# Four more products on constants on TensorE: two behind the transposes of the expert stage's input, two behind the gate's logits

## The chip, the cores and the metric

One program runs on the eight cores of one Trainium2 chip. The cores do not talk to each other; each computes 256 of the 2048 rows of the output. The metric is the device time of the slowest core in microseconds (us), lower is better. Cores 0 to 3 are on one die, cores 4 to 7 on the other. The data are float32, 2048 rows of 256 features, with a 2048x2048 adjacency matrix.

## What is computed

A graph layer with a residual, a Mamba block with a residual, and a mixture of eight experts, all of which see every row. Cut to what matters:

```python
x = x + relu(norm(adj + I) @ layernorm(x) @ W.T + b)
h = layernorm(x)
x1 = mamba_block(rmsnorm(h, w_rms1), ...) + h
y = rmsnorm(x1, w_rms2)                          # the expert stage starts here
g = softmax(y @ W_gate, axis=-1)                 # 8 gates per row
h_e = silu(y @ W1[e] + b1[e])                    # for e in 0..7, 512 wide
o_e = h_e @ W2[e] + b2[e]
out = x + sum_e g[:, e] * o_e + x1
```

## The kernel before

Every engine has its own list of instructions, written by hand in the order in which it runs them, and semaphores tie the lists together. TensorE's list has three parts. Until about 200 us it multiplies the adjacency matrix by the projected features (line 738), with the projections of the Mamba block between. From about 200 to 250 us the last Mamba blocks and the scan of the core's own rows run, mostly on VectorE, ScalarE and GpSimd, and TensorE waits often. From about 260 us on it multiplies the eight experts without a pause.

The change lies where the second part ends and the third begins. Two row tiles of 128 rows (TB = 2) and two halves of the 256 features (CD = 2) are handled:

- `w_out` (line 947) adds the scan's output to the output projection; `mamba_done` lets VectorE form x1 (line 1602), its squares (line 1606), the root with GpSimd (line 684) and a Newton step (lines 1331 to 1335), and the scaled rows `xm` (line 1614), which sit in the buffer xrow.
- TensorE turns `xm` by four transposes (line 973), one for each tile and half. `xm_turned` lets ScalarE (line 1287) and VectorE (line 1617) copy one half each from PSUM to `xmT` (in the buffer zw).
- Once both copies are there (`xmT_kept`, CD of them) TensorE makes the gate's logits: eight products with only eight columns each (line 1015). At the same time ScalarE rounds `xmT` to `xm_high` (line 1289) and VectorE takes the rest, `xm_low` (line 1621). They lie in shared_parts.
- Then `first_layer(0)` starts: 24 products of 128x256 elements that `matmul_split` (line 64) issues, three for each product of float32 split in a high and a low part. Two transposes of the gates (line 1024), `first_layer(1)`, four products of the bias rows (line 1031), and 336 further products of line 64 follow.

`keep_clock(n)` (line 882) issues n products of the constants `ident` and `ones`, 128x256 elements each, into the first 256 columns of PSUM bank X_ (bank 7). Nobody reads these. Before the change it is called with 23 ahead of the output projection and with 9 behind it. The granted clock of TensorE has two levels in this trace, 1.2 and 2.4 GHz (0.50 and 1.00 in the rows), beside a third of 0.81 that shows late on some cores. The products of `keep_clock` give TensorE something to do while it waits.

Bank X_ is next written by the two transposes of the gates (line 1024); the copies of `xmT` read banks 1 and 0, the logits go to bank T_ (bank 2).

Of the kernel before, what the change touches and what calls it, by code (L numbers as in the profile page):

```python
# [83 lines left out]
def build_program(force_general=False):  # L84
# [21 lines left out]
    with ctx:  # L106
# [591 lines left out]
        def _(pe):  # L698
# [180 lines left out]
            def keep_clock(n, bank=X_):  # L879

                for _ in range(n):
                    pe.matmul(ps[:, bank, 0:BL], ident[:, :], ones[:, :], start=True, stop=True,
                              skip_group_check=True)
# [86 lines left out]
            for t in range(TB):  # L970
                pe.wait_ge(xm_made, t + 1)
                for a in range(CD):
                    ins = pe.transpose(ps[:, 1 - a, t * P:(t + 1) * P],
                                       xm[:, t, a * P:(a + 1) * P], ident[:, :])
            ins.then_inc(xm_turned, 1)
            pe.wait_ge(xmT_kept, CD)
            def first_layer(e):
                at = 0 if e % 2 else I_
                if e >= 2:

                    pe.wait_ge(h_low_made, 2 * (e - 1))
                pe.wait_ge(w1_high, e + 1)
                pe.wait_ge(w1_low, e + 1)
                for m in range(CI):
                    to = ps[:, at + m // 2, (m % 2) * BL:(m % 2 + 1) * BL]
                    for a in range(CD):
                        c = slice(a * DI + m * P, a * DI + (m + 1) * P)
                        ins = matmul_split(pe, to, (weights_high(e)[:, c], weights_low(e)[:, c]),
                                           (xm_high[:, a, :], xm_low[:, a, :]), a == 0, a == CD - 1)
                    ins.then_inc(hid_done, 1)  # L990
# [22 lines left out]
            for t in range(TB):  # L1013
                for a in range(CD):
                    ins = pe.matmul(ps[:, T_, t * NE:(t + 1) * NE], xmT[:, a, t * P:(t + 1) * P],
                                    vcol(V_WG + a * NE, NE), start=(a == 0), stop=(a == CD - 1),
                                    skip_group_check=True)
            ins.then_inc(logits_done, 1)
            pe.wait_ge(x_high, 1)
            pe.wait_ge(x_low, 1)  # L1020
            first_layer(0)
# [772 lines left out]
```

## Time and profile before

| what | us |
|---|---|
| median of 3 runs | 317.24 |
| lowest and highest of them | 315.68, 317.45 |
| the profiled execution, device time | 316.88 |
| span of its slowest core (core 7), first to last instruction | 314.8 |
| spans of all eight cores | 311.2 to 314.8 |
| TensorE busy with products, core 7 | 285.1 (91%) |
| VectorE, ScalarE, GpSimd busy, core 7 | 212.9, 178.9, 122.7 |

The profiled execution's device time is 2.1 us over the span of its slowest core. The span runs from the core's first to its last instruction. All eight cores were recorded, and each has its own timeline that begins at its own first instruction; the time of the kernel is set by whichever core has the longest span. A row's granted clock is a mean over its stretch: 1.00 is 2.4 GHz, 0.50 is 1.2 GHz.

### The profile page before, as it was taken

How to read it: one execution, taken by the hardware profiler on the slowest of the kernel's cores; microseconds unless marked ns; L12 is line 12 of the kernel's file. 1: busy time of each engine (PE TensorE's matmuls, PEld its weight loads, DVE VectorE, ACT ScalarE, POOL GpSimd, SP SyncE). 2: the span in 40 equal slices, each digit the busy share in tenths (PEclk: the TensorE clock that was granted, in tenths of full speed). 3: DMA queues.
4: the chain of work that ended last, by engine and by line, in shares of the span. 5: the costliest groups of instructions: out<-in, count | busy, mean ns of one | idle time of the engine just before them, and what ended most of it. 6: DMA issues, size and time to landing. Idle time of an engine off the chain costs nothing.

```text
span 314.8 us, 5361 instructions; the slowest of 8 cores (311.2 to 314.8 us)
## 1 busy us (share of the span) xinstructions
PE 285.1 (91%) x1484; PEld 248.1 (79%) x1484; DVE 212.9 (68%) x475; ACT 178.9 (57%) x334; POOL 122.7 (39%) x161
## 2 busy tenths in 40 slices
PE   1798999989999999999999999694779979999994
PEld 0587988778988888888888888482557769999994
DVE  1689889853429284694949678887678864576652
ACT  0454412111136285786959687899887836885450
POOL 1468688861100101522406061425198129733000
PEclk9997999999999999999999999979559996999999
DMA  7999999972100040304021030300300000000001
GB/s 171 292 351 333 344 349 336 308 252 86 50 2 1 6 132 3 137 1 140 0 70 71 4 133 1 140 0 15 130 1 2 0 0 3 1 2 0 2 0 39
DMA packets 6912, 30.75 MB, mean 98 GB/s; under 512 B 856, under 2 KB 1632, under 8 KB 4704
## 3 DMA queue, kind: packets, MB, share of 16 engines
q1 hardware_dynamic: 6736, 30.13, 28.9%
q10 hardware_dynamic: 144, 0.26, 0.3%
q8 instruction: 12, 0.20, 0.2%
q14 instruction: 20, 0.16, 0.2%
HBM read 29.86 MB, written 0.52 MB: 97 GB/s over the span
## 4 chain that ended last, share of the span: by engine, by line
PE 61%; DMA 11%; SPq 9%; issue 6%; DVE 6%; ACT 5%; POOL 1%; DVEq 0%; ACTq 0%; POOLq 0%
PE ps L738 27%; PE ps L64 16%; DMA arena<-adj_t 11%; PE ps L835 8%; SPq L472 5%; PE ps L855 5%; SPq L471 3%; PE ps L875 1%; PE ps L812 1%; PE ps L887 1%; DVE shared L1366 1%; POOL arena L652 1%; DVE win L1454 1%; DVE shared L1454 1%; SPq L468 1%
## 5 line engine op out<-in xcount | busy, mean ns | idle before, releaser
L738 PE MATMUL ps<-zw,arena 128*128 128x256 f32 x512 | 116.1, 381 | 0.0
L738 PEld LDWEIGHTS ps<-zw,arena 128*128 128x128 f32 x512 | 96.1, 190 | 14.1 <-issue 1.7
L1434 DVE SCALAR_TENSOR_TENSOR ps<-shared,vec,ps 128x256 f32<-128x256 f32 x96 | 38.4, 484 | 14.7 <-ACT ps L1175 14.7
L1366 DVE TENSOR_REDUCE shared<-arena 128x256 f32<-128x2048 f32 x8 | 29.6, 3703 | 3.9 <-DMA arena<-adj_t 3.8
L596 POOL TENSOR_TENSOR arena<-arena,shared 128x1024 f32<-128x1024 f32 x6 | 14.2, 2361 | 43.2 <-ACT ps L1175 41.6
L64 PE MATMUL ps<-shared_parts,arena_parts 128*128 128x256 f32 x192 | 27.3, 303 | 0.7 <-DVE shared_parts L1621 0.7
L64 PEld LDWEIGHTS ps<-shared_parts,arena_parts 128*128 128x128 f32 x192 | 26.3, 213 | 0.8 <-issue 0.8
L835 PE MATMUL ps<-shared,win 128*128 128x256 f32 x112 | 25.3, 379 | 0.0
L64 PE MATMUL ps<-arena_parts,shared_parts 128*128 128x256 f32 x192 | 24.6, 286 | 0.0
L64 PEld LDWEIGHTS ps<-arena_parts,shared_parts 128*128 128x128 f32 x192 | 23.9, 195 | 0.3 <-issue 0.3
L835 PEld LDWEIGHTS ps<-shared,win 128*128 128x128 f32 x112 | 21.3, 190 | 2.9
L586 POOL TENSOR_TENSOR qr<-q,mhalf 128x4 f32<-128x4 f32 (+1 forms) x9 | 8.7, 971 | 36.5 <-DVE q L1398 36.5
L1267 ACT ACTIVATE ps<-ps,vec 128x256 f32<-128x256 f32 x32 | 13.0, 446 | 11.5 <-PE ps L64 11.4
L855 PE MATMUL ps<-shared,wx 128*128 128x256 f32 x64 | 16.6, 405 | 2.6 <-ACT shared L1184 2.6
L718 PE MATMUL ps<-shared 128*128 128x256 f32 x64 | 16.6, 413 | 1.1 <-DVE shared L1352 1.1
L680 POOL TENSOR_TENSOR arena_parts<-arena,arena_parts 128x1024 fp32r<-128x1024 f32 x6 | 14.3, 2392 | 8.1 <-ACT arena_parts L1254 8.1
L1071 ACT ACTIVATE zw<-zw,deg 128x256 f32<-128x256 f32 x16 | 7.2, 501 | 17.1 <-POOL deg L521 17.1
L1648 DVE TENSOR_TENSOR shared_parts<-ps,shared_parts 128x512 fp32r<-128x512 f32 x16 | 11.0, 688 | 8.3 <-ACT shared_parts L1273 8.3
L855 PEld LDWEIGHTS ps<-shared,wx 128*128 128x128 f32 x64 | 12.1, 200 | 4.8 <-issue 3.3
L1361 DVE TENSOR_REDUCE shared<-arena 128x256 f32<-128x1024 f32 x8 | 15.6, 1948 | 0.4 <-issue 0.4
L718 PEld LDWEIGHTS ps<-shared 128*128 128x128 f32 x64 | 12.9, 208 | 3.5 <-issue 1.5
L1116 ACT ACTIVATE shared<-ps,vec 128x256 f32<-128x256 f32 x14 | 5.9, 471 | 16.5 <-PE ps L812 16.5
(194 smaller groups left out, 504.7 us busy)
## 6 DMA issues: line engine op xcount, KB each, us to landing
arena<-adj_t SPq DMA_DIRECT2D x16, 1024.0 KB, 31.1
arena<-w SPq DMA_DIRECT2D x16, 512.0 KB, 4.0
xrow<-x SPq DMA_DIRECT2D x4, 512.0 KB, 8.0
win<-w_in SPq DMA_DIRECT2D x1, 1024.0 KB, 28.0
wout<-w_out SPq DMA_DIRECT2D x1, 512.0 KB, 26.4
shared<-gnn_wt ACTq DMA_DIRECT2D x1, 256.0 KB, 6.0
wx<-w_x SPq DMA_DIRECT2D x1, 256.0 KB, 25.9
shared<-w_dt SPq DMA_DIRECT2D x1, 256.0 KB, 24.3
```

Of the source, the lines that this page charges most:

```text
L64: ins = pe.matmul(to, lhs[a], rhs[b], start=start and i == 0, stop=stop and i == len(passes) - 1, skip_group_check=True)
L472: sync.dma_start(arena[b][:, HEAD:NT, :], adj_t[b, :, HEAD:NT]).then_inc(adj_tail[b], 16)
L596: pool.tensor_tensor(du(b), delta(b), u_buf[:, b % 2], ALU.mult).then_inc(du_made, 1)
L680: pool.tensor_tensor(weights_low(e)[:, 0:W1S], weights(e)[:, 0:W1S], weights_high(e)[:, 0:W1S], ALU.subtract).then_inc(w1_low, 1)
L718: ins = pe.matmul(ps[:, 4 + i % 2, t * D:(t + 1) * D], zT[:, c, at:at + P], w_gnn[:, c, :], start=(c == 0), stop=(c == CD - 1), skip_group ...
L738: ins = pe.matmul(ps[:, GNN_BANK[k], i * D:(i + 1) * D], arena[t // TB][:, j, (t % TB) * P:(t % TB + 1) * P], zw[:, j, :], start=start, st ...
L835: ins = pe.matmul(ps[:, conv_bank(b) + m // 2, (m % 2) * BL:(m % 2 + 1) * BL], win[:, c, m * P:(m + 1) * P], src[:, c, :], start=(c == 0), ...
L855: ins = pe.matmul(ps[:, xdbl_bank(b), 0:BL], wx[:, m, :], u_buf[:, b % 2, m, :], start=(m == 0), stop=(m == CI - 1), skip_group_check=True)
L1267: act.activation(hid[:, m, :], hid[:, m, :], ACT.Silu, bias=vcol(V_B1 + CI * e + m))\
L1361: dve.tensor_reduce(headsum[:, i % 2, :], arena[b][:, POOLED:HEAD, :].rearrange("p j l -> p l j"), AX, ALU.add).then_inc(heads_summed, 1)
L1366: dve.tensor_reduce(colsum[:, i % 2, 0, :], arena[b][:, HEAD:NT, :].rearrange("p j l -> p l j"), AX, ALU.add).then_inc(cols_summed, 1)
L1434: ins = dve.scalar_tensor_tensor(u, stage[:, i, j:j + BL], vcol(V_CW + TAPS * i + j), u, ALU.mult, ALU.add)
```

## The change

After the last of the four transposes, with its signal `xm_turned` as before, two products on constants are issued, ahead of the wait for the two copies. After the last of the logits' products, with its signal `logits_done` as before, two more are issued, ahead of the waits for `xm_high` and `xm_low`. No wait, no signal and no other engine's list is altered.

```diff
@@ -973,6 +973,7 @@
                     ins = pe.transpose(ps[:, 1 - a, t * P:(t + 1) * P],
                                        xm[:, t, a * P:(a + 1) * P], ident[:, :])
             ins.then_inc(xm_turned, 1)
+            keep_clock(2)
             pe.wait_ge(xmT_kept, CD)
             def first_layer(e):
                 at = 0 if e % 2 else I_
@@ -1016,6 +1017,7 @@
                                     vcol(V_WG + a * NE, NE), start=(a == 0), stop=(a == CD - 1),
                                     skip_group_check=True)
             ins.then_inc(logits_done, 1)
+            keep_clock(2)
             pe.wait_ge(x_high, 1)
             pe.wait_ge(x_low, 1)
             first_layer(0)
```

TensorE's list from the products of `keep_clock(9)` to the end of `first_layer(0)`, before and after; line numbers behind the first insertion are one higher, behind the second two. The first name in a row is what is written, the others what is read.

```order
 L882 MATMUL ps<-ones,ident 128x256 x9
 L973 MATMUL ps<-ident,xrow 128x128 x4
-L1015 MATMUL ps<-vec,zw 128x8 x4
+L882 MATMUL ps<-ones,ident 128x256 x2
+L1016 MATMUL ps<-vec,zw 128x8 x4
+L882 MATMUL ps<-ones,ident 128x256 x2
 L64 MATMUL ps<-shared_parts,arena_parts 128x256 x24
```

Nothing has moved past anything else; two pairs stand in places where TensorE's list had only a wait. In the trace each float32 product appears as two, so the nine products of `keep_clock(9)` are 18 rows there, the four products of the logits eight, and each new pair will be four.

## Rows read from the trace of the kernel before

**Rows 1.** All cores: span from first to last instruction, and mean granted TensorE clock.

```profile
core 0: 314.5 us, clock 0.964
core 1: 314.5 us, clock 0.953
core 2: 311.2 us, clock 0.973
core 3: 313.3 us, clock 0.970
core 4: 312.9 us, clock 0.963
core 5: 313.7 us, clock 0.963
core 6: 314.4 us, clock 0.970
core 7: 314.8 us, clock 0.952
```

**Rows 2.** Chain that ended last, core 7: start, duration, engine, what it wrote, line.

```profile
257.37 0.49 DVE zw L1617
...
258.68 0.70 DVE shared_parts L1621
259.38 0.35 issue
259.73 5.46 PE ps L64 x24
```

**Rows 3.** Timeline, TensorE, core 7: start, duration, instructions, in brackets idle before.

```profile
252.22 4.05 PE L882 MATMUL ps<-ones,ident 128*128 128x256 f32 x18
256.58 0.67 PE L973 MATMUL ps<-ident,xrow 128*128 128x128 f32 x4 [0.32 <-DVE xrow L1614]
258.00 1.03 PE L1015 MATMUL ps<-vec,zw 128*128 128x8 f32 x8 [0.74 <-DVE zw L1617]
259.73 5.46 PE L64 MATMUL ps<-shared_parts,arena_parts 128*128 128x256 f32 x24 [0.70 <-DVE shared_parts L1621]
...
268.56 1.13 PE L1031 MATMUL ps<-shared 8*128 8x256 f32 x4
```

**Rows 4.** Groups, TensorE, core 7, 252 to 260: busy, mean ns of one.

```profile
L882 PE MATMUL ps<-ones,ident 128*128 128x256 f32 x18 | 4.0, 379 | 0.0
L1015 PE MATMUL ps<-vec,zw 128*128 128x8 f32 x8 | 1.0, 255 | 0.7 <-DVE zw L1617 0.7
L973 PE MATMUL ps<-ident,xrow 128*128 128x128 f32 x4 | 0.7, 286 | 0.3 <-DVE xrow L1614 0.3
```

**Rows 5.** Timeline, TensorE, core 0, the same place.

```profile
260.81 1.03 PE L1015 MATMUL ps<-vec,zw 128*128 128x8 f32 x8 [0.74 <-DVE zw L1617]
262.54 3.10 PE L64 MATMUL ps<-shared_parts,arena_parts 128*128 128x256 f32 x24 [0.70 <-DVE shared_parts L1621]
...
268.65 1.13 PE L1031 MATMUL ps<-shared 8*128 8x256 f32 x4
```

**Rows 6.** Timeline, TensorE, core 1: the first layer of expert 0.

```profile
261.02 4.61 PE L64 MATMUL ps<-shared_parts,arena_parts 128*128 128x256 f32 x24 [0.70 <-DVE shared_parts L1621]
```

**Rows 7.** Timeline, TensorE, core 4: the same instructions.

```profile
259.39 4.37 PE L64 MATMUL ps<-shared_parts,arena_parts 128*128 128x256 f32 x24 [0.70 <-DVE shared_parts L1621]
```

**Rows 8.** Timeline, TensorE, core 5: the same instructions.

```profile
259.93 4.51 PE L64 MATMUL ps<-shared_parts,arena_parts 128*128 128x256 f32 x24 [0.73 <-DVE shared_parts L1621]
```

**Rows 9.** Timeline, TensorE, core 6: the same instructions.

```profile
261.94 3.10 PE L64 MATMUL ps<-shared_parts,arena_parts 128*128 128x256 f32 x24 [0.70 <-DVE shared_parts L1621]
```

**Rows 10.** Windows, core 7: length, engines' busy times, then granted clock, DMA share, GB/s.

```profile
259.00:265.00 6.00, 5.30 (x26) 5.23 (x26) 2.25 (x6) 2.40 (x5) 5.42 (x3) 0.50 0.01 4
270.00:290.00 20.00, 20.00 (x164) 20.00 (x164) 14.90 (x19) 15.42 (x28) 8.48 (x4) 0.95 0.00 1
```

**Rows 11.** Windows, core 0, with the same columns.

```profile
270.00:290.00 20.00, 20.00 (x169) 20.00 (x169) 16.24 (x19) 16.68 (x31) 11.45 (x5) 1.00 0.01 1
```

## Prediction, made before the changed kernel ran

> **What bounds the kernel now.** I read the list of cores first, because the time is that of the slowest [rows 1]: core 7 with 314.8 us, but cores 0, 1 and 6 are within 0.4 us of it, and core 2 is 3.6 us faster. All cores do the same work, so whatever differs between them is timing. The device time of this execution, 316.88 us, is 314.8 plus 2.1 us around the span; the median of the three runs, 317.24, lies 0.4 us above it.
>
> Next I read the chain of core 7 at the place of the change [rows 2]. The first layer of expert 0 (24 products of line 64) starts 0.35 us after VectorE has made `xm_low` (258.68 + 0.70 = 259.38), and from there TensorE alone is the chain. Ahead of it the chain goes through VectorE and ScalarE and not through the products of the logits. So between the transposes and the first layer TensorE has spare time; the timeline shows how much [rows 3]: 0.74 us idle between the transposes and the logits, 0.70 us between the logits and the first layer, 0.32 us ahead of the transposes.
>
> The third view is TensorE's granted clock. On core 7 it is 0.50 from 259 to 265 us [rows 10], that is 1.2 GHz instead of 2.4. The engine ran its products on constants without a pause until 256.3 and then had the three gaps with short work between. The same 24 products take 5.46 us on core 7 [rows 3] and 3.10 us on core 0 [rows 5] and core 6 [rows 9]. Cores 1, 4 and 5 show 4.61, 4.37 and 4.51 us [rows 6 to 8]. So four of the eight cores lose the full clock here, though the gaps are the same to 0.03 us on cores with and without the fall: what decides between them isn't in the kernel's own work.
>
> **What a fall costs.** On core 7 the way from the start of the first layer to the bias rows of line 1031 is 268.56 - 259.73 = 8.83 us [rows 3], on core 0 it is 268.65 - 262.54 = 6.11 us [rows 5]; the fall costs 2.72 us. On the other three I take the 24 products alone: 1.51 us on core 1, 1.27 on core 4, 1.41 on core 5, each against 3.10 [rows 5 to 8]. All of that is on the path, since TensorE doesn't pause until the end.
>
> **What the change adds.** Four calls' worth of products, of which each is two rows in the trace (line 882 with nine calls is 18 rows), so four rows in each of the two gaps. 18 of them span 4.05 us, with 379 ns for one [rows 3, 4]; their starts are thus (4.05 - 0.38) / 17 = 0.216 us apart. Four take 0.86 us of the engine and 0.90 us by the mean. That is more than the idle time of 0.74 and 0.70 us, so they don't simply vanish. But a row's idle time is counted from the modelled end of a pipelined product, and the next one can start earlier. The last transpose starts at about 257.25 - 0.29 = 256.96, those before it came about 0.13 us apart ((0.67 - 0.29) / 3), so the first added row starts at about 257.09 and the fourth is through at 257.95; the logits began at 258.00. The last row of the logits starts at about 259.03 - 0.26 = 258.77 and they come 0.11 us apart; the added ones then fill 258.88 to 259.74, and the first layer began at 259.73. By this the cost is 0.01 us. If nothing overlapped, the first pair would delay the logits by 257.25 + 0.90 - 258.00 = 0.15 us, and the second the first layer by 259.03 + 0.15 + 0.90 - 259.73 = 0.35 us. The nearest rows for two groups back to back are those of line 882 itself, which overlap, so I take a value near the lower end, **0.1 us**, on every core, and keep 0 to 0.35. A cost below nothing is not excluded for the clock, and stands in the next part; for the order of the list it is, as no wait is taken away. What hides the added work is the copy of VectorE (0.49 us) and its `xm_low` (0.70 us) with ScalarE's rounding between them [rows 2]; without that cover each pair would cost its whole 0.86 us. Behind the added products in TensorE's queue stand the waits for the copies and for `xm_high`, `xm_low`, and VectorE waits only for signals that are given ahead of them, so nobody else is held up beyond the 0.15 us of the logits. Their bank isn't read or written by others in these 3 us.
>
> **What the clock gives back.** With the pairs in place TensorE works from the last transposes to the end almost without a pause: the only gap left is the 0.32 us ahead of the transposes. The trace of before has no such case here. The rows bound it: nothing, if the clock falls as before, or the fall's whole price on each of the four cores. I take the whole, because 0.86 + 0.86 us of full-sized products replace idle time in the 3.5 us from 256.27 to 259.73 of which before only the transposes and logits were filled.
>
> **The sum, core by core.** Core 7 becomes 314.8 - 2.7 + 0.1 = 312.2, core 1 314.5 - 1.5 + 0.1 = 313.1, core 4 312.9 - 1.3 + 0.1 = 311.7, core 5 313.7 - 1.4 + 0.1 = 312.4. But core 0 and core 6 kept their clock and have nothing to win: they come to 314.6 and 314.5. They are slow for another reason, since core 0 reaches the logits 2.81 us later than core 7 (260.81 against 258.00, [rows 3, 5]), from the stages ahead, which the change doesn't touch. So the slowest core goes from 314.8 to 314.6, and this execution's time from 316.88 to 316.7 us. In an execution where the slowest core is one with a fall and late cores are fewer, the gain is larger; the two runs near 317.3 may be such. I forecast **316.6 us**, 0.3 below the profiled run and 0.6 below the median (0.2%). A measurement of this kernel can tell about 0.5% from no change, 1.6 us, so this is no change that shows. What is worth about 1.7 us on half of the cores ((2.7 + 1.5 + 1.3 + 1.4) / 4) is worth little in the slowest of eight.
>
> **Rival 1: cores with the fall set the time in most executions.** Two of the three runs lie above the profiled one, at 317.24 and up to 317.45. If the slowest core in them was late and fell as well, the change takes off the fall's smaller price, 1.3 to 1.5 us, or up to 2.7, until the next core without a fall is last. From 317.24 that gives 315.0 to 315.9, about 315.4. For it: core 7 is the slowest here and has the fall. Against it: in this execution the two late cores 0 and 6 both kept the clock, and a late core that fell would have been at 316 us or more in the span (314.5 + 1.5), 318 in device time, which no run shows. Chance 0.16; in some two thirds of it the gain is over 0.5%.
>
> **Rival 2: the change doesn't do what it says.** The clock falls all the same on some cores, because the transposes and the narrow logits count for little and the stretch stays too thin, or it falls at another place. Then the slowest core keeps its 314.8 and pays the 0.1 us: 317.0 in the profiled execution, 317.3 against the median. For it: cores with equal gaps behave differently, so I don't know the condition. Against it: the products of line 882 filled the stretch ahead, 252.2 to 256.3, and the clock was full there. Chance 0.12.
>
> The Trainium skill ("TensorE: Matmul & The Clock Gate", section "Why this matters for your kernels") asks only that TensorE has no single idle gap several times longer than the longest one here. By that rule no clock would fall in these stages, before or after, and the change would cost its 0.1 us and bring nothing, 317.0 us. This case's trace speaks against it: the longest gap is 0.74 us and core 7 fell to 0.50 [rows 3, 10].
>
> **Rival 3, slower: more cores at the full clock bring on the third level.** Core 7 shows 0.95 in 270 to 290 us [rows 10], core 0 shows 1.00 [rows 11], with both dense. Core 7 reaches line 1031 no later than core 0 (268.56 against 268.65) and still ends its span 0.3 us after it (314.8 against 314.5). Such a stretch takes 0.05 x 20 = 1.0 us of the clock, and 0.3 to 0.4 us of it show in the span. If the change made it come to the late cores too, core 0 would be at 314.6 + 0.3 to 314.6 + 1.0, so 317.0 to 317.7 us. It turns into a loss against 314.8 once it costs core 0 over 0.2 us, and into one that shows (318.8) only where the reduced clock lasts for most of the expert stage, seven or more times that price of 0.3. Against it: on this die, cores 4, 5 and 7 had fallen at 259, and the dip came to it all the same, while core 0, which hadn't, shows none. Chance 0.08, half of it slower by over 0.5%.
>
> The Trainium skill (the same page, section "Seeing it yourself") tells of a limiter that takes a whole die to 13/16 of the clock when three of its cores run dense products. By it the change would make the dip likelier, since more cores would be dense at full clock at once. The 0.95 of core 7 agrees with it; the 1.00 of core 0, whose die is as dense, doesn't.
>
> **How the numbers follow.** The forecast, clock held and a late unfallen core last, has 0.64. Its own range is 316.0 to 317.3, from the spread of the late cores and the 0 to 0.35 us of cost. Rival 1 reaches down to 315.0, rival 2 and rival 3 up to 317.8. I give 315.1 to 317.8, which leaves out the deepest part of rival 1 and the upper part of rival 3. Faster by over 0.5% (below 315.65 us): 0.11 from rival 1 and 0.02 from a low draw of the forecast itself, 0.13. Slower by over 0.5% (above 318.8): 0.04 from rival 3. The same: 0.83.
>
> **What would show it right or wrong.** In the profile after, line 882 should have four rows between lines 973 and 1016 and four behind, with starts 0.22 us apart, and the first layer should start within 0.1 us of 1.72 us after the logits began (0.35 us later at worst). The 24 products of expert 0 should take 3.1 us on all eight cores and the window behind the logits should show 1.00. If some core still shows over 4 us, rival 2 holds. If the slowest core is one that reaches the logits at about 258 us, the max over cores isn't what I think. If the spans of all cores fall below 313.5, then the late cores have gone, and a change ahead of 250 us, which I exclude, must be looked for. A granted clock of 0.95 or less in 270 to 290 us on die 0 would speak for rival 3.

## The result and the profile after

| | before | changed |
|---|---|---|
| median of 20 runs, us | 317.27 | 315.42 |
| the runs, one of each left out, us | 315.12 to 316.15 (7), 317.10 to 318.06 (12) | 314.65 to 315.91 (19) |
| ratio, 95% interval | | 0.9955 (0.994 to 0.997) |
| profiled execution: device time, slowest span, us | 316.88, 314.8 | 315.91, 314.3 |

The run left out of each column (340.79 and 338.48 us) was disturbed, and such slow runs are left out of every comparison below. The ratio is 0.45% faster, 1.4 us; the medians differ by 1.85 us because the runs of before form two groups. That is the first thing to see. All runs of the changed kernel lie in or below the lower group.

The list of cores of the changed kernel, span and mean granted clock, against [rows 1]:

```profile
core 0: 312.9 us, clock 0.967
core 1: 313.5 us, clock 0.969
core 2: 310.7 us, clock 0.971
core 3: 314.3 us, clock 0.964
core 4: 311.1 us, clock 0.971
core 5: 311.1 us, clock 0.975
core 6: 313.9 us, clock 0.967
core 7: 313.3 us, clock 0.960
```

The slowest span fell by only 0.5 us, from 314.8 to 314.3; the other half of this execution's gain lies outside the spans, since the device time is 2.1 us above the slowest span before and 1.6 us above it after. The experiments below show that this belongs to the comparison: in 58 of 101 runs of the kernel before (those of control among them) the device time is 1.69 to 2.73 us above the slowest span, in the other 43 and in all 130 runs of altered kernels 1.49 to 1.67. Even narrow, which saves nothing else, has this. So in the experiments some 0.3 to 0.4 us of a gain in device time lies outside the spans, and narrow has it without keeping the clock; where that time is spent, no run here shows. The column of the slowest spans below is free of it.

The timeline of TensorE on the slowest core, core 3, at the place of the change, against [rows 3, 5]:

```profile
259.10 0.67 PE L973 MATMUL ps<-ident,xrow 128*128 128x128 f32 x4 [0.32 <-DVE xrow L1616]
259.61 1.03 PE L882 MATMUL ps<-ones,ident 128*128 128x256 f32 x4
260.51 1.03 PE L1016 MATMUL ps<-vec,zw 128*128 128x8 f32 x8
261.40 1.11 PE L882 MATMUL ps<-ones,ident 128*128 128x256 f32 x4
262.24 3.14 PE L64 MATMUL ps<-shared_parts,arena_parts 128*128 128x256 f32 x24
```

The four added rows stand in each gap (the logits are four products, shown as eight rows), and no idle time is left but the 0.32 us ahead of the transposes. From the transposes to the logits it is 1.41 us (260.51 - 259.10), as on core 7 before (1.42), and from there to the first layer 1.73 us, as before. The 24 products take 3.12 to 3.14 us on all eight cores, against 4.37 to 5.46 on four of them before [rows 3, 6 to 8] and 3.10 or 3.11 on the others. In the windows of core 3, whose columns are those of [rows 10], the clock is full in both stretches:

```profile
259.00:265.00 6.00, 5.90 (x43) 5.41 (x44) 3.30 (x8) 2.30 (x4) 4.18 (x3) 1.00 0.02 4
270.00:290.00 20.00, 20.00 (x169) 20.00 (x168) 15.99 (x19) 16.42 (x31) 11.14 (x5) 1.00 0.00 1
```

The chain that ended last shows what changed in kind. Before, it went through VectorE's copy and `xm_low` [rows 2]; on core 3 it now runs through TensorE itself, since the added products fill the gaps to the edge:

```profile
259.77 0.86 PE ps L882 x4
260.64 0.91 PE ps L1016 x8
261.54 0.97 PE ps L882 x4
262.51 2.87 PE ps L64 x24
```

### The profile page after: what moved, and what is told of

The parts are those of the page before. It is cut to its first block, busy times and chain, and to the rows that moved or that the text cites. A ratio compares the mean times of both kernels' runs of the same rounds, so it can differ in the third digit from the quotient of the medians.

```text
span 314.3 us, 5377 instructions; the slowest of 8 cores (310.7 to 314.3 us)
## 1 busy us (share of the span) xinstructions
PE 286.3 (91%) x1492; PEld 248.2 (79%) x1492; DVE 214.8 (68%) x475; ACT 178.7 (57%) x334; POOL 122.9 (39%) x161
## 4 chain that ended last, share of the span: by engine, by line
PE 63%; DMA 12%; DVE 6%; SPq 5%; issue 5%; ACT 4%; POOL 2%; DVEq 0%; ACTq 0%; POOLq 0%
PE ps L738 29%; PE ps L64 15%; DMA arena<-adj_t 12%; PE ps L835 8%; PE ps L855 6%; SPq L472 3%; SPq L471 2%; PE ps L812 1%; PE ps L887 1%; DVE shared L1368 1%; PE ps L875 1%; POOL arena L652 1%; POOL arena L642 1%; DVE win L1456 1%; DVE shared L1456 1%
## 5 line engine op out<-in xcount | busy, mean ns | idle before, releaser
L738 PE MATMUL ps<-zw,arena 128*128 128x256 f32 x512 | 117.8, 385 | 0.0
L738 PEld LDWEIGHTS ps<-zw,arena 128*128 128x128 f32 x512 | 97.3, 192 | 14.6 <-issue 1.7
L64 PE MATMUL ps<-shared_parts,arena_parts 128*128 128x256 f32 x192 | 24.5, 284 | 0.0
L64 PEld LDWEIGHTS ps<-shared_parts,arena_parts 128*128 128x128 f32 x192 | 23.6, 192 | 0.1
L855 PE MATMUL ps<-shared,wx 128*128 128x256 f32 x64 | 18.7, 444 | 2.6 <-ACT shared L1186 2.6
L855 PEld LDWEIGHTS ps<-shared,wx 128*128 128x128 f32 x64 | 13.6, 224 | 5.3 <-issue 3.3
L882 PE MATMUL ps<-ones,ident 128*128 128x256 f32 x72 | 16.4, 381 | 0.2 <-issue 0.2
```

The lines of the kernel that those rows point to most:

```text
L64: ins = pe.matmul(to, lhs[a], rhs[b], start=start and i == 0, stop=stop and i == len(passes) - 1, skip_group_check=True)
L738: ins = pe.matmul(ps[:, GNN_BANK[k], i * D:(i + 1) * D], arena[t // TB][:, j, (t % TB) * P:(t % TB + 1) * P], zw[:, j, :], start=start, st ...
L855: ins = pe.matmul(ps[:, xdbl_bank(b), 0:BL], wx[:, m, :], u_buf[:, b % 2, m, :], start=(m == 0), stop=(m == CI - 1), skip_group_check=True)
```

## The experiments

All ratios are against the kernel before, measured beside it on the same chip. There were three such measurements: the first four rows, the next four, and the last four, with before at 318.4, 318.8 and 317.5 us; the first was on another chip than the other two. "Slowest span" is the mean over the runs of the longest of eight spans. "Fell" counts the cores of the profiled execution whose 24 products took over 4 us.

| kernel | ratio (95%) | slowest span (before) | fell |
|---|---|---|---|
| control | 0.9993 (0.997 to 1.002) | 316.5 (316.7) | 3 of 8 |
| narrow | 0.9991 (0.996 to 1.002) | 316.6 (316.7) | 2 |
| second_pair | 0.9974 (0.995 to 1.000) | 316.0 (316.7) | 1 |
| first_pair | 0.9953 (0.993 to 0.998) | 315.4 (316.7) | 0 |
| after2 | 0.9952 (0.992 to 0.998) | 315.5 (316.8) | 0 |
| double | 1.0003 (0.997 to 1.003) | 317.2 (316.8) | 0 |
| early_only | 0.9989 (0.996 to 1.002) | 316.6 (316.8) | 5 |
| early_pairs | 0.9919 (0.989 to 0.995) | 314.4 (316.8) | 0 |
| after3 | 0.9966 (0.993 to 1.000) | 314.6 (315.6) | 0 |
| single | 0.9930 (0.990 to 0.996) | 314.0 (315.6) | 0 |
| full_first | 0.9893 (0.985 to 0.994) | 312.9 (315.6) | 0 |
| full_pairs | 0.9877 (0.983 to 0.993) | 312.4 (315.6) | 0 |

**control**: the kernel before once more.

> The kernel before once more, to see all cores of many runs. Theory A (the clock falls behind the transposes on about half of the cores, late ones among them, and the slow group of runs above 317 us is the runs in which a core that was late from the stages ahead also fell): the profile shows the 24 products of expert 0 at 4.3 to 5.6 us on about half of the cores and 3.1 on the others; the slowest span of each run is over 315.0 us in the runs above 317, with a mean clock at or below 0.963 on that core. Theory B (a late core never falls; the changed kernel won by something else): no core that reaches the logits after 260 us shows more than 3.2 us for the 24 products, and the slowest spans stay at 314.8 or below. Time 317.0 us by both, ratio 1.000.

Theory B is refuted, since cores 4 and 7 reached the logits after 260 us and fell. Of theory A, the falls are there, though on three cores and not on half. That the slow group of the first measurement consists of such runs isn't shown, since the spans of its runs of before are not on record and the runs here form no two groups. The slowest core of the profiled execution (318.42 us) is core 4, and its timeline shows a core that is both late and fallen:

```profile
260.74 1.03 PE L1015 MATMUL ps<-vec,zw 128*128 128x8 f32 x8 [0.74 <-DVE zw L1617]
262.47 5.46 PE L64 MATMUL ps<-shared_parts,arena_parts 128*128 128x256 f32 x24 [0.70 <-DVE shared_parts L1621]
```

It reached the logits at 260.74 us, as late as core 0 did in the first profile [rows 5], and lost its clock like core 7 there. Three of the eight cores of this execution, by the list of cores:

```profile
core 3: 315.3 us, clock 0.968
core 4: 316.9 us, clock 0.961
...
core 7: 315.9 us, clock 0.951
```

Without its fall (2.7 us by my sum) core 4 would be at 314.2 and core 3, which kept its clock, would be last with 315.3 (core 7 fell too): an estimate of 1.6 us less in this execution, where the first profile promised 0.3. My clock bound for the slowest core, 0.963, was met (0.961), but two of the eleven runs above 317 had a slowest core at 0.967, so the mean clock alone doesn't tell a fallen core.

**narrow**: both pairs, 8 columns each.

```diff
+            def keep_narrow(n):
+                for _ in range(n):
+                    pe.matmul(ps[:, X_, 0:8], ident[:, :], ones[:, 0:8], start=True, stop=True,
+                              skip_group_check=True)
             ins.then_inc(xm_turned, 1)
+            keep_narrow(2)
...
             ins.then_inc(logits_done, 1)
+            keep_narrow(2)
```

> Both pairs at their places but each product with 8 columns instead of 256, so the list has the same number of instructions and almost none of the work. If it is TensorE's work that holds the clock, the clock falls as in the kernel before (about half of the cores over 4.2 us for the 24 products) and the ratio is 0.999 to 1.001. If any instruction in the gap is enough, all cores show 3.1 us and the ratio is that of the changed kernel, 0.9955.

The timeline of its slowest core, core 7, span 317.2 us:

```profile
260.11 0.51 PE L888 MATMUL ps<-ones,ident 128*128 128x8 f32 x4
261.01 1.03 PE L1022 MATMUL ps<-vec,zw 128*128 128x8 f32 x8 [0.39 <-DVE zw L1625]
261.90 1.00 PE L888 MATMUL ps<-ones,ident 128*128 128x8 f32 x4
262.77 5.46 PE L64 MATMUL ps<-shared_parts,arena_parts 128*128 128x256 f32 x24
```

The same number of instructions leaves no idle gap above 0.40 us by the rows, and two cores fell, fewer than the half that I had expected, against none of 72 in the profiles with full-width products behind the transposes. The ratio is that of no change. So neither the number of instructions nor the idle time as the rows count it makes the difference between narrow and the changed kernel; what differs is that the added products are 8 and not 256 columns wide.

**first_pair** and **second_pair**: one pair each.

> The pair behind the transposes alone. If each pair helps by what it fills, this is nearly the whole effect, because it stands in the middle of the thin stretch: the 24 products at 3.1 us on at least seven cores, first layer 1.73 us after the logits began, ratio to before 0.995 to 0.998 (315.4 to 316.3 us). If the pair only moves the fall, two or more cores still show over 4 us and the ratio is 0.998 to 1.000. If the added products cost time on the path, the logits come over 0.1 us later behind the transposes than 1.41 us.

> The pair behind the logits alone. By the same theory it fills as many products (0.86 us of TensorE) as the first pair, so also 3.1 us on most cores and a ratio of 0.995 to 0.999; where one pair isn't enough, one to three cores still show over 4 us. If the second pair costs time, the first layer starts over 1.78 us behind the logits, against 1.73 before.

The pair behind the transposes alone reaches what both reach, 0.9953 with no core fallen and its 24 products at 3.10 to 3.12 us. The pair behind the logits reaches 0.9974 and leaves one fall, on core 2:

```profile
259.12 1.03 PE L1015 MATMUL ps<-vec,zw 128*128 128x8 f32 x8 [0.74 <-DVE zw L1618]
260.00 1.62 PE L882 MATMUL ps<-ones,ident 128*128 128x256 f32 x4
261.06 4.46 PE L64 MATMUL ps<-shared_parts,arena_parts 128*128 128x256 f32 x24
```

The four added rows take 1.62 us here and not 1.1, and the first layer starts 1.94 us after the logits, not 1.73: products that run into the fall cost time on the path as well. The intervals of the two kernels overlap, so that the first pair is the better one is likely and not shown.

**single**: `keep_clock(1)` in both places.

> One product in each place instead of two, 0.43 us of TensorE in each gap. If what counts is how much of the thin stretch is filled, half the work leaves some falls: one to three cores in eight over 4 us for the 24 products, and a ratio to before of 0.996 to 0.999. If it is enough that no gap is longer than 0.3 us or so, all cores show 3.1 us and the ratio is 0.994 to 0.997.

I expected one to three falls and saw none; the ratio of 0.9930 is at least as good as that of two (0.9966 in the same measurement, the intervals overlap). Half the filling was enough in this profile, and it takes less of the gap:

```profile
260.60 1.03 PE L1016 MATMUL ps<-vec,zw 128*128 128x8 f32 x8 [0.31 <-DVE zw L1619]
261.48 0.68 PE L882 MATMUL ps<-ones,ident 128*128 128x256 f32 x2
262.32 3.11 PE L64 MATMUL ps<-shared_parts,arena_parts 128*128 128x256 f32 x24 [0.17 <-issue]
```

**double**: `keep_clock(4)` in both places.

> Four products in each place instead of two: 1.73 us of TensorE in gaps of 0.74 and 0.70 us. My step on the cost says that 0.86 us just fits and all beyond it is on the path: the logits come 0.8 to 0.9 us later behind the transposes (2.2 to 2.35 us instead of 1.41), the first layer 0.8 to 0.9 us later behind the logits (2.5 to 2.65 us instead of 1.73), each core 1.6 to 1.8 us later than with two, ratio to before 1.000 to 1.002. If the engine's queue hid them, both distances would stay as they are.

Core 1:

```profile
261.23 0.67 PE L973 MATMUL ps<-ident,xrow 128*128 128x128 f32 x4 [0.32 <-DVE xrow L1616]
261.74 1.89 PE L882 MATMUL ps<-ones,ident 128*128 128x256 f32 x8
263.47 0.95 PE L1016 MATMUL ps<-vec,zw 128*128 128x8 f32 x8
264.28 1.97 PE L882 MATMUL ps<-ones,ident 128*128 128x256 f32 x8
265.90 3.21 PE L64 MATMUL ps<-shared_parts,arena_parts 128*128 128x256 f32 x24
```

The logits start 2.24 us behind the transposes, 0.83 more than with two, and the first layer 2.43 us behind the logits, 0.70 more, on every core. So two products fit to within 0.02 us, and almost all of every further one is on the path. From the transposes to line 1031 (here 1033) it is 10.89 us against 9.28 with two, so the loss of 1.6 us eats the gain, ratio 1.0003. The first distance is as I expected, the second a little shorter (I had said 2.5 at least).

**after2** and **after3**: the changed kernel again.

> The changed kernel again, beside the kernel before on the same chip as the others of this call. The theory (a core whose clock falls loses 1.3 to 2.7 us; with both pairs none falls) expects a ratio of 0.994 to 0.997, all eight cores at 3.1 us for the 24 products, and no slowest span from a core that fell. If the gain came from the chip of the first measurement, the ratio is over 0.998.

> The changed kernel on the same chip as the two, to compare them with it. Ratio to before 0.994 to 0.997 as in the two measurements so far, no core above 3.2 us for the 24 products, distances of 1.41 us from the transposes to the logits and 1.73 us from there to the first layer.

0.9952 and 0.9966, each with no fall. In the second, core 7 took 1.76 us from the logits to the first layer and 3.10 us for the 24 products; everything else as expected.

**early_only** and **early_pairs**: products on constants in six waits between 200 and 235 us, without and with the two pairs. Some need a wait of their own, so that the bank they write is free.

```diff
+            pe.wait_ge(gnn_read, NT)
+            keep_clock(3, 0)
             turn(OWN + 1)
+            pe.wait_ge(gnn_read, NT)
+            keep_clock(2, 0)
             in_proj(OWN)
             gate_proj()
+            pe.wait_ge(ones_made, 1)
+            keep_clock(4, X_)
             x_proj(OWN - 1)
+            keep_clock(4, T_)
             dt_proj(OWN - 1)
             first_b(OWN - 1)
             x_proj(OWN)
+            pe.wait_ge(gate_made, CI)
+            keep_clock(4, DT_)
             dt_proj(OWN)
...
+            keep_clock(4, 1)
             pe.wait_ge(gs_made, CI)
```

> The kernel before with the six early groups and without the two pairs. The fall behind the transposes should still come on about half of the cores (24 products at 4.3 to 5.6 us) and the slowest core should now be one with a fall; against early_pairs it should be slower by the full price of a fall, 1.5 to 2.7 us, since no core is late any more and the fall alone decides: ratio to before 0.990 to 0.996. If the two pairs were worth only what they are worth in the kernel as it was, the difference is 1.4 us or less.

> The changed kernel with products on constants in six more waits between 200 and 235 us (3, 2, 4, 4, 4 and 4 of them, in banks that are idle there). Theory: the cores that reach the logits late do so because their clock was at 0.5 for 10 to 17 us in that stretch. Then the clock stays at 1.00 from 200 to 240 us on most cores, the logits start at 256 to 258 us on all cores, the spread of spans shrinks to below 2.5 us, and the time falls by a further 2 to 3 us (ratio to before 0.985 to 0.990). Rival: the lateness comes from the stage ahead (the adjacency stage, transfers), then the start of the transposes still spreads over 3 us, and the ratio is 0.994 to 0.998.

This pair of runs separates the two kernels most clearly. The early groups alone bring 0.9989 (I had expected 0.990 to 0.996), with five of eight cores fallen, such as core 0:

```profile
261.01 5.46 PE L64 MATMUL ps<-shared_parts,arena_parts 128*128 128x256 f32 x24 [0.67 <-DVE shared_parts L1631]
```

With the pairs behind them it is 0.9919, and the two intervals don't touch: 2.2 us of slowest span (316.6 to 314.4). In the kernel as it was the pairs are worth 0.3 to 0.5%, 0.9 to 1.3 us of slowest span. That they are worth more here is likely; the intervals of the ratios are too wide to show it.

My reason for expecting more was that a fall would now set the slowest core. The profile of early_only doesn't bear that out. By its list of cores and the first layer on core 1:

```profile
core 0: 315.6 us, clock 0.972
core 1: 315.6 us, clock 0.989
```

```profile
263.53 3.11 PE L64 MATMUL ps<-shared_parts,arena_parts 128*128 128x256 f32 x24 [0.70 <-DVE shared_parts L1631]
```

Core 1 kept its clock and is as slow as core 0, so without the falls this execution would have gained nothing; the 2.2 us is a difference of means over runs, and no single profile shows it. early_pairs missed its expectation (0.985 to 0.990) too and lies between it and the 0.994 of the rival named there: the spans still spread over 2.9 us (310.8 to 313.7), and core 6 reached the logits only at 260.33 us.

**full_pairs** and **full_first**: the early groups enlarged to 3, 2, 7, 4, 6 and 5 products, and 4 more ahead of `first_b(OWN)`; with both pairs, or the first alone.

> The changed kernel with the early groups made to fit the idle time that early_pairs still showed: 3, 2, 7, 4, 6 and 5 products and 4 more behind the first half of the output projection (it showed 1.66, 1.07, 0.89 and 2.05 us idle at those four places). If the clock is what makes cores late here, the falls left between 227 and 245 us go, the granted clock is 0.995 or more on at least six cores, the logits start between 256.5 and 259 us and the ratio to before is 0.986 to 0.991. If the rest of the lateness comes from the adjacency stage (its last product ended between 193.2 and 196.2 us), the spread of spans stays at 2 to 3 us and the ratio at 0.990 to 0.993.

> The same with the pair behind the transposes alone. If one pair there is enough to hold the clock, the 24 products take 3.07 us on all cores and the ratio is that of full_pairs within 0.001. If it only lowers the odds of a fall, one or two cores in eight show over 4 us, and since one such core sets the time the ratio is 0.002 to 0.006 higher than that of full_pairs.

The fastest and the slowest core of full_pairs, by the list of cores:

```profile
core 1: 310.0 us, clock 1.000
...
core 3: 312.7 us, clock 0.993
```

This beats both kernels, with 0.9877 and 313.71 us against 317.51 for before and 315.98 for the changed kernel beside it. It also shows where a part of the lateness came from. From the transposes of line 812 at about 195 us to the logits, the kernel before needs 65.64 us on core 0 (its 260.81 is in [rows 5]) and 63.21 us on core 2:

```profile
195.17 0.60 PE L812 MATMUL ps<-ident,shared 128*128 128x128 f32 x4
```

```profile
194.69 0.60 PE L812 MATMUL ps<-ident,shared 128*128 128x128 f32 x4
...
257.90 1.03 PE L1015 MATMUL ps<-vec,zw 128*128 128x8 f32 x8 [0.74 <-DVE zw L1617]
```

full_pairs needs 63.05 us on core 3, its slowest core:

```profile
196.23 0.60 PE L812 MATMUL ps<-ident,shared 128*128 128x128 f32 x4
...
259.28 1.03 PE L1027 MATMUL ps<-vec,zw 128*128 128x8 f32 x8
```

All eight cores lie between 62.98 and 63.08 us there, and those of full_first between 62.96 and 63.06. In both the granted clock is 1.00 from 200 to 310 us on every core. The windows from 204 to 240 us of before on core 0 and core 2 and of full_pairs on core 3, with the columns of [rows 10]:

```profile
204.00:240.00 36.00, 24.39 (x82) 17.66 (x82) 26.64 (x72) 30.27 (x55) 17.88 (x18) 0.81 0.10 35
204.00:240.00 36.00, 25.74 (x93) 19.37 (x93) 28.97 (x75) 32.99 (x60) 19.91 (x20) 0.82 0.10 32
204.00:240.00 36.00, 33.51 (x149) 26.14 (x148) 29.13 (x77) 32.50 (x61) 20.54 (x20) 1.00 0.12 43
```

With the falls gone, the differences over this stretch are gone. How much a core loses isn't told by its mean clock, though: core 0 and core 2 have 0.81 and 0.82 and differ by 2.4 us. What decides that is not shown. What still sets the cores of full_pairs apart is older than this stretch, since line 812 starts between 196.23 us on core 3 and this on core 1:

```profile
193.44 0.60 PE L812 MATMUL ps<-ident,shared 128*128 128x128 f32 x4
```

These 2.8 us are about the whole spread of its spans (310.0 to 312.7), as the second half of my expectation had it; I didn't try that part. Fewer cores than expected, four and not six, have a mean clock of 0.995 or more over their whole span. full_first is at 0.9893, within 0.002 of full_pairs and without a fall, with intervals that overlap widely: whether the second pair adds anything is open.

## Why the prediction was right or wrong

**The fall and what it costs: right.** In the profiles of the four kernels without full-sized products in the gaps (before, control, narrow, early_only) 14 of 32 cores fell; in the nine with them behind the transposes none of 72 did. From the transposes to line 1031 the fallen cores of the first profile need 1.3 to 2.7 us more than the others, as summed. Which cores fall in a kernel without the pairs stays open.

**Cost of the added products: right in kind, a little too high.** I took 0.1 us from bounds of 0 and 0.35. The two distances grew by 0.00 us; only the 24 products behind the second pair take 0.02 to 0.04 us longer (3.12 to 3.14 against 3.10). From the transposes to line 1031 it is 9.27 to 9.29 us against 9.25 or 9.26 on the cores of before that kept their clock. The working by starts, 0.01 us, was nearer than my allowance, and double shows the edge I computed: 0.86 us fit, the next 0.86 cost 0.83 and 0.70.

**The sum core by core: the step that failed.** Forecast 316.6 us, 0.6 below the median; measured 315.42, 1.85 below it, and 1.4 by the ratio. I let late cores that keep their clock set the time after the change, which is true (cores 3 and 6 with 314.3 and 313.9 do, and I had 314.6), but I took them to set it before the change too. The step that failed is "a late core that fell would have been at 316 us or more in the span (314.5 + 1.5), 318 in device time, which no run shows". Such cores exist: in control the slowest core is one, with 316.9 us of span and 318.42 of device time. In 31 of the 33 runs of before beside it the slowest span is 316 us or more. The step also added the 2.1 us of one execution around the span. In 43 of 101 runs of this kernel it is only 1.5 to 1.7, so such a core can come to 317.5, and the 317.45 that I had in front of me may have been one.

So the case was Rival 1, which I had given 0.16, as far as control and early_pairs show it; for the upper group of the first measurement itself (317.10 to 318.06) it is argued, as the spans of those runs aren't on record, and a part of that group's distance may be the time outside the spans. The gain that Rival 1 named (to about 315.4) is the measured time, which is luck to this decimal: a part of the gain, 0.3 to 0.4 us in the experiments, comes from outside the spans, and neither it nor my forecast had that.

**Rival 2 (the clock falls anyway): wrong** in the profiles with the pair behind the transposes; second_pair shows it once. On the two cores of narrow that fell, no gap between the products of line 882 and the first layer is above 0.39 us. That speaks once more against the rule of the Trainium skill ("TensorE: Matmul & The Clock Gate", section "Why this matters for your kernels"), which guards against drops of the clock by keeping single idle gaps from growing several times longer than any here.

**Rival 3 (the third level): not seen.** Core 7 shows 1.00 in 270 to 290 us after, where [rows 10] had 0.95, and so do all cores there and in the twelve experiments' profiles. The dip in the first profile belonged to that execution.

```profile
270.00:290.00 20.00, 20.00 (x169) 20.00 (x168) 16.32 (x19) 15.63 (x29) 10.40 (x5) 1.00 0.01 2
```

The chances put 0.83 on a change within 0.5%; the ratio of 0.9955 is just inside, and its interval reaches to 0.994. The median of 315.42 is below the 315.65 where I had set that bound, and it is inside my range of 315.1 to 317.8 only because Rival 1 was allowed for. That the change came out as one that doesn't show is thus luck as much as judgement.

## What to carry to other kernels

Where the slowest of several cores sets the time and a loss strikes each core by chance, don't read its worth from one execution: what matters is how often it meets a core that is late already, so compare the longest span over many runs. Compare the device time less that span as well; here it differed between kernels by 0.3 to 0.4 us in the mean. Filling waits of TensorE with full-width products was free here up to 0.86 us a wait and cost nearly its full time beyond it, so size them by the spacing of the starts (0.216 us a row). Look for the earlier stretches of the same kind too, and judge them together with the last: the six early groups alone showed nothing (0.9989), while the enlarged ones on top of the change brought another 2.3 us, more than the change itself.

## What the runs showed of the hardware

On two of eight cores of narrow the clock fell to 1.2 GHz although no idle gap between the products of line 882 and the first layer was above 0.39 us by the rows; the work in between was transposes and products of 8 columns. With four full-width rows of 0.86 us in all behind the transposes no core fell (0 of 64, all kernels with at least that many), nor did one with half of that in each gap, in the one profile that was taken. A core whose clock falls just ahead of the expert stage loses 1.3 to 2.7 us. Between 195 us and the logits the cores of before take 0.2 to 2.6 us longer than those of full_pairs, whose clock stays at 1.00, though the mean clock of core 0 and core 2 in 204 to 240 us is the same to 0.01 (0.81 and 0.82) and they differ by 2.4 us.
